# Cross-attention of a decoder layer: the attention output's eviction ahead of the next query's rope step, and the rope sum on GpSimd

### What is the reference?

```python
q = (query @ Wq).reshape(nb, q_len, H, D).transpose(0, 2, 1, 3)
k = (key @ Wk).reshape(nb, q_len, KVH, D).transpose(0, 2, 1, 3)
v = (value @ Wv).reshape(nb, q_len, KVH, D).transpose(0, 2, 1, 3)
...
q = q * cos + _rotate_half(q) * sin
k = k * cos + _rotate_half(k) * sin
...
scores = jnp.einsum('bhqd,bhkd->bhqk', q, k) / jnp.sqrt(jnp.float32(D))
scores = jnp.where(mask == 0, jnp.float32(-1000000000.0), scores)
attn = jax.nn.softmax(scores, axis=-1)
x = jnp.einsum('bhqk,bhkd->bhqd', attn, v)
x = x.transpose(0, 2, 1, 3).reshape(nb, q_len, H * D)
return x @ Wo
```

### What was edited?

In the order of work, the step PV (eviction of the attention output) of each half section moves one place ahead of a rope step: the first ahead of the rope step of query head 0, the second ahead of that of head 2. The sum of the two rope terms, t1 + sw, goes from VectorE's rope step to GpSimd, which does it in its step q right behind its product of sw and the sine.

```diff
@@ -1124,8 +1124,8 @@
 
             nxt = tg + 1
             out = [("w2", tg, 0), ("N", tg, 1), ("q", nxt, 0), ("w2", tg, 1), ("T", tg, 0), ("q", nxt, 1),
-                   ("w2", tg, 2), ("rope", nxt, 0), ("PV", tg, 0), ("w2", tg, 3), ("q", nxt, 2), ("T", tg, 1),
-                   ("rope", nxt, 1), ("q", nxt, 3), ("rope", nxt, 2), ("PV", tg, 1), ("Y", tg, 0),
+                   ("w2", tg, 2), ("PV", tg, 0), ("rope", nxt, 0), ("w2", tg, 3), ("q", nxt, 2), ("T", tg, 1),
+                   ("rope", nxt, 1), ("q", nxt, 3), ("PV", tg, 1), ("rope", nxt, 2), ("Y", tg, 0),
                    ("rope", nxt, 3), ("w1", tg, 0), ("Y", tg, 1), ("w1", tg, 1), ("Y", tg, 2), ("w1", tg, 2),
                    ("w1", tg, 3), ("S", nxt, 0), ("Y", tg, 3), ("S", nxt, 1), ("N", nxt, 0)]
 
@@ -1346,7 +1346,7 @@
 
         @block.gpsimd
         def _(pool):
-            start(pool, s_t2, s_nm)
+            start(pool, s_t2, s_r, s_nm)
             def step(i, kind, tg, n, more):
                 if kind == "q":
                     j, e = q_event(i, tg, n)
@@ -1354,6 +1354,9 @@
                     c = (tg % GROUPS) * GT
                     pool.wait_ge(s_sw.sem, s_sw.at(j, e))
                     nc.gpsimd.tensor_tensor(sw[:, o:o + GT], sw[:, o:o + GT], sinx[:, c:c + GT], ALU.mult).then_inc(s_t2.sem, 1)
+                    pool.wait_ge(s_t1.sem, s_t1.at(j, e))
+                    pool.wait_ge(s_t2.sem, s_t2.at(j, e))
+                    nc.gpsimd.tensor_tensor(t1[:, o:o + GT], t1[:, o:o + GT], sw[:, o:o + GT], ALU.add).then_inc(s_r.sem, 1)
                 if kind == "N":
                     j, u = s_event(i, tg, n)
                     pool.wait_ge(s_ri.sem, s_ri.at(j, u))
@@ -1365,7 +1368,7 @@
 
         @block.vector
         def _(v):
-            start(v, w_lo, s_t1, s_r, s_rl, s_mx, s_ri, s_ol, s_xr, s_st)
+            start(v, w_lo, s_t1, s_rl, s_mx, s_ri, s_ol, s_xr, s_st)
             def step(i, kind, tg, n, more):
                 if kind == "w1":
                     split_lo(v, i + 1, 0, w1_h, w1_l, n)
@@ -1380,9 +1383,6 @@
                 if kind == "rope":
                     j, e = q_event(i, tg, n)
                     o = (n % 2) * GT
-                    v.wait_ge(s_t2.sem, s_t2.at(j, e))
-                    v.wait_ge(s_t1.sem, s_t1.at(j, e))
-                    nc.vector.tensor_tensor(t1[:, o:o + GT], t1[:, o:o + GT], sw[:, o:o + GT], ALU.add).then_inc(s_r.sem, 1)
                     sl = slice((tg % 2) * 2048, (tg % 2 + 1) * 2048)
                     hi = q_h[:, sl].rearrange("p (c h q) -> p c h q", h=HPG, q=S)[:, :, n, :]
                     lo = q_l[:, sl].rearrange("p (c h q) -> p c h q", h=HPG, q=S)[:, :, n, :]
```

### What did one profiled run look like?

One profiled execution on the slowest core, in us unless ns is written; L12 is line 12 of the kernel. 1 busy time (PEld: TensorE's weight loads), 2 busy tenths in 40 slices (PEclk: granted clock), 3 DMA queues, 4 the chain that ended last, 5 costly groups with the idle time before them and its releaser, 6 DMA issues. The chain is left out here.

```text
span 2122.5 us, 36664 instructions
## 1 busy us (share of the span) xinstructions
PE 1833.2 (86%) x12128; PEld 1372.0 (65%) x12128; DVE 1435.3 (68%) x2299; ACT 1135.7 (54%) x2779; POOL 688.5 (32%) x606
## 2 busy tenths in 40 slices
PE   3767676866799959999999999999999968999998
PEld 2556565655677747777777777777777744555555
DVE  6698887968544555556656566665566657878776
ACT  2556464645444436555556555565555536666664
POOL 0444343432022212222222222222222204666665
PEclk9768787875899979999999999999999979999999
DMA  6000000000432221111102011110110021111102
GB/s 201 1 2 1 2 1 1 2 1 2 139 116 105 89 87 40 31 40 40 40 10 62 17 44 35 40 40 30 40 40 20 11 80 31 41 50 40 40 0 80
DMA packets 80907, 89.56 MB, mean 42 GB/s; under 512 B 10800, under 2 KB 55984, under 8 KB 80688
## 3 DMA queue, kind: packets, MB, share of 16 engines
q1 hardware_dynamic: 75824, 86.85, 12.8%
q10 hardware_dynamic: 4992, 1.49, 0.3%
HBM read 67.34 MB, written 20.97 MB: 42 GB/s over the span
## 5 line engine op out<-in xcount | busy, mean ns | idle before, releaser
L1356 POOL TENSOR_TENSOR swx<-swx,sinx 128x512 f32<-128x512 f32 x128 | 165.7, 1295 | 276.2 <-ACT swx L1307 276.2
L114 PE MATMUL psX<-wo_h,ot_h 128*128 128x512 f32 x512 | 209.3, 409 | 38.1 <-DVE x_res L1417 38.1
L1324 ACT ACTIVATE pr_x<-psX,mx_x 128x64 f32<-128x64 f32 x512 | 152.7, 330 | 136.9 <-DVE mx_x L1397 136.6
L114 PE MATMUL psX<-xtx_h,wq_h 128*128 128x512 f32 x512 | 214.1, 418 | 3.9 <-issue 3.9
L1362 POOL TENSOR_TENSOR pr_x<-pr_x,rinv_x 128x512 f32<-128x512 f32 x64 | 66.9, 1046 | 455.8 <-DVE rinv_x L1403 455.8
L1315 ACT ACTIVATE q_h<-t1x 128x512 f16<-128x512 f32 x128 | 80.8, 631 | 238.0 <-DVE t1x L1385 238.0
L115 PE MATMUL psX<-xtx_l,wq_h 128*128 128x512 f32 x512 | 201.9, 394 | 0.0
L116 PE MATMUL psX<-xtx_h,wq_l 128*128 128x512 f32 x512 | 201.8, 394 | 0.0
L115 PE MATMUL psX<-wo_l,ot_h 128*128 128x512 f32 x512 | 200.3, 391 | 0.0
L116 PE MATMUL psX<-wo_h,ot_l 128*128 128x512 f32 x512 | 200.0, 391 | 0.0
L1591 PE MATMUL psF<-xtf_h,wgu 128*128 128x512 f16 x448 | 173.8, 388 | 7.2 <-issue 2.8
(11 more groups left out here) (201 smaller groups left out, 5248.1 us busy)
## 6 DMA issues: line engine op xcount, KB each, us to landing
v_scratch<-v_out SPq DMA_DIRECT2D x32, 256.0 KB, 2.2
k_scratch<-k_out SPq DMA_DIRECT2D x32, 256.0 KB, 2.5
stage_x<-in_wq SPq DMA_DIRECT2D x32, 256.0 KB, 2.7
k_x<-k_scratch SPq DMA_DIRECT2D x32, 256.0 KB, 3.3
v_x<-v_scratch SPq DMA_DIRECT2D x32, 256.0 KB, 3.4
stage_x<-in_wo SPq DMA_DIRECT2D x32, 256.0 KB, 2.8
x_res<-in_x SPq DMA_DIRECT2D x4, 1024.0 KB, 13.8
ctx_in<-in_ctx SPq DMA_DIRECT2D x16, 256.0 KB, 3.8
```

Source lines behind the costliest of these rows:

```text
L114: nc.tensor.matmul(out, wh, xh, start=first, stop=False)
L1324: last = nc.scalar.activation(pr[:, o:o + S], psS[n][:, c * S:(c + 1) * S], ACT.Exp, bias=mx[:, n * 8 + c:n * 8 + c + 1], accum_out=sums[: ...
L1356: nc.gpsimd.tensor_tensor(sw[:, o:o + GT], sw[:, o:o + GT], sinx[:, c:c + GT], ALU.mult).then_inc(s_t2.sem, 1)
```

### How fast was the old version?

| what | value |
|---|---|
| median of 3 runs | 2125.95 us (2120.18 to 2129.09) |
| the profiled execution, its own time | 2124.25 us |
| span of its trace | 2122.5 us |
| TensorE busy | 1833.2 us (86%) |
| VectorE busy | 1435.3 us (68%) |
| ScalarE busy | 1135.7 us (54%) |
| GpSimd busy | 688.5 us (32%) |
| mean granted TensorE clock | 0.922 |

### What did the forecast say?

TensorE was taken to bound the cross-attention, idle mainly once a section until VectorE's x_res. 31 x 1.44 = 45 us, less some 4 us for small waits, about 42 off 2126: 2084 us, range 2074 to 2100.

### Did it help?

New time over old: 0.9767, so faster.

The changed kernel takes 2074.64 us (median of 4 runs, 2070.81 to 2079.28) against 2125.7 us (4 runs): a ratio of 0.9767, 95% interval 0.9752 to 0.9783, 51 us less. The span of the profiled execution falls from 2122.5 to 2072.1 us, at the same mean granted clock of 0.922.

The account below looks back on a forecast made before the run.

Parts of the forecast that it names:

- The stall and its end: Cross-attention, third output projection: TensorE's wait for x_res, 1.36 us plus 0.08 for a slower first matmul, vanishes in about 31 sections.
- The change cuts this chain twice: Chain from head 2's rope sum via q_h, ot_h, ot_l to x_res: eviction leaves the rope step's shadow, sum goes to GpSimd.
- x_res near 1022, some 2 us before TensorE needs it: First output tile's residual sum on VectorE: expected about as soon as its projection ends, so the stall vanishes.
- less some 4 us for small waits that show up behind it: Deduction from the 45 us gain, for waits at pt_x and the norm's entry once the stall is gone.
- The way to end not faster: GpSimd and VectorE overlap, later q_h and q_l delay scores some 1.4 us a section; about 2126 us; within 0.5%: chance 0.06.
- The clock: TensorE's granted clock, claimed to stay near full as before the change.

### Why was the prediction right?

The main cause: in each of 31 sections TensorE stood still for VectorE's x_res, the instruction that adds the first output tile to the residual and so frees the PSUM bank that the third tile's projection needs. x_res stood in VectorE's queue behind the rope step of query head 2, whose sum came late. With the sum on GpSimd that idle time, 38.1 us in the trace, is 0.0, and this half of the diff alone takes the kernel to 2073.24 us, no slower than both halves (2074.64). That it is the place in the queue, and not VectorE's load, two kernels show that keep the sum on VectorE: both have the eviction ahead of the rope step and VectorE busy for 1404.6 and 1403.4 us, and the one that also has x_res ahead of it takes 2086.85 us, the other 2102.46.

- **The stall and its end.** The prediction gave 1.44 us a section, from one section of the trace. The ordinary section became 1.41 us shorter (28.78 to 27.37). Right.
- **"The change cuts this chain twice"** (the eviction moves ahead of the rope step, and the sum leaves VectorE). Right as mechanisms, but the cuts do not add. With the eviction ahead of the rope step and the sum left on VectorE, the kernel took 2102.46 us, since sum, hand-over and q_l still stood ahead of x_res; with the sum on GpSimd the order made no difference to the time (2073.24 us without the new order, 2074.64 with it).
- **"x_res near 1022, some 2 us before TensorE needs it."** Too good: it ends about 1.4 us before (1014.30 against 1015.67). The prediction gave q_l, which stands ahead of x_res, no time on this path; beside GpSimd's sum one q_l took 1.50 us (0.69 before), and x_res began 0.5 us behind the end of its tile's projection (1013.62 against 1012.73 + 0.39). The slack still was enough. Three products of VectorE, 1.81 us in all, put ahead of x_res used it up and brought back a stall of 0.41 us of idle time.
- **The term that was mis-sized: "less some 4 us for small waits that show up behind it".** On the whole none showed up; about 5 us more than the 45 were gained. (45 less 4 is 41; the forecast of 2084 goes by 42.) TensorE's idle time for pt_x, the transposed attention weights, fell from 6.1 to 3.3 us, and that for xn_x, the input of the next norm, moved from 15.9 to 16.9. The eight sections that open a round gained 2.24 us each, not 1.44, which is 6 us over the forecast. One of them before the change, on ScalarE's and TensorE's timelines:

```profile
927.50 0.63 ACT L1315 ACTIVATE q_h<-t1x 128x512 f16<-128x512 f32 x1 [1.90 <-DVE t1x L1385]
...
930.87 0.60 ACT L1331 ACTIVATE pt_x<-psX 128x512 f32<-128x512 f32 x1
...
931.52 1.14 PE L1264 MATMUL psX<-pt_x,v_x 64*128 64x256 f32 x8 [0.40 <-ACT pt_x L1331]
...
939.78 0.50 PE L114 MATMUL psX<-wo_h,ot_h 128*128 128x512 f32 x1 [1.45 <-DVE x_res L1417]
```

There the stall for x_res was longer (1.45 of idle time, not 1.20). The splits of Wo, which VectorE and ScalarE do in such a section alone, are the likely reason; no run isolates them. And the second product of the attention weights and the values (line 1264) waited another 0.40 for pt_x, which stood on ScalarE behind the rope step of head 0, for whose sum ScalarE had waited 1.90. Both waits are gone in the same section after; the first such product still waits 0.25 there. So 42 us off were forecast and 51 measured. 2074.64 lies just inside the lower end of the range (2074 to 2100): the four runs spread from 2070.81 to 2079.28, so that the median fell inside was luck, and the forecast was too cautious by 9 us.

- **The way to end not faster** (GpSimd and VectorE slow each other until the scores wait for q_l) did not come: the contention is there, but in the trace of the changed kernel no wait of TensorE in the cross-attention ends with q_l. It did appear where the sum stayed on VectorE and x_res went first: 3.8 us of idle time at the scores.
- **The clock**, as forecast, did not move: 0.99 to 1.00 in each 100 us from 800 to 1600 us before and after.

The Trainium skill's page "Perfetto Trace Analysis", section "Optimizing Scalar/DVE Operations", warns that moving work between VectorE and GpSimd might not help, as they share an SBUF read port. Taken alone, that would speak against the move. The runs show both sides of it. VectorE's busy time fell by only 81 us (1435.3 to 1354.1) though sums of 136.9 us left it: q_l alone grew by 40.2 us (88.6 to 128.8). And the move still gave the whole gain, because what counted was when x_res comes, not how busy VectorE is.

### What carries over to other kernels?

Where the bounding engine waits once per loop turn for an in-order engine that is only 60% busy, list what stands ahead of the awaited instruction in that engine's queue, and which of it waits for a third engine: taking that out, or moving the awaited instruction ahead of it, is worth the stall. The engine's load as such says little: here two kernels with VectorE equally busy (1404.6 and 1403.4 us) took 2102.46 and 2086.85 us. Two repairs of one wait need not add, so time each alone; here moving the sum did all of it, and putting the eviction and x_res first, with the sum left in place, did 40 of 51 us. Size such a stall in every kind of loop turn (here a turn that opens a round gained half as much again as the others), and say how much slack the repair leaves, since the next change will eat into that first.

### What did the runs show of the hardware?

GpSimd and VectorE hold each other up: a VectorE operation on two SBUF inputs that starts while GpSimd works ends about 0.55 us after GpSimd does. In the kernel before this held for all 85 of the 128 sums of the two rope terms that started so (0.54 to 0.56 us); in the changed kernel 92 of the 128 q_l started so, and ended 0.54 to 0.66 us after it. In the changed kernel GpSimd's sum ran from 1011.86 to 1013.15 and q_l, begun at 1012.20, ended at 1013.70; before the change the sum on VectorE ended at 1022.83, GpSimd's product at 1022.28 (1020.99 + 1.29). Without GpSimd beside it the same sum takes 0.68 us, as in the kernel with the new order alone. VectorE operations with one input in PSUM keep their length: ot_l beside GpSimd's product takes 1.29 us for its two, and x_res 0.69. Over the kernel, q_l's mean rose from 0.69 to 1.01 us, and GpSimd's sum has a mean of 1.41 where an undisturbed one takes 1.29; the one that started at 1008.64, while a q_l ran (1008.30 to 1009.05), took 1.53. The Trainium skill's page "SBUF — State Buffer", section "SBUF: two separate sides", says that the pair of ports shared by the two engines is an exclusive lock, taken by whichever starts first, and that VectorE takes part with two SBUF inputs; the trace agrees, with the 0.55 us above.
